# Splitting each load of expert weights by rows, 120 and 8, in an eight-core mixture-of-experts kernel

## The chip, the cores and the metric

The kernel runs on 8 cores of one Trainium2 chip, each core on its own two of the sixteen sequences. The cores exchange nothing. The time is device microseconds of the slowest core, and lower is better.

## What is computed

Embedding with a layer norm, one attention layer of the Nystrom kind (12 heads of 16, 64 landmarks, an inverse by six iterations), and then a soft mixture of 32 experts, each with a two-layer network of width 768 on 32 slots. The expert weights are 37.7 MB in f32, and every core reads all of them. Cut to the part that the change touches:

```python
logits = einsum("bld,des->bles", xn, phin)
d_w, c_w = softmax(logits, over slots), softmax(logits, over experts and slots)
slots = einsum("bld,bles->besd", xn, d_w)
h  = gelu(einsum("besd,edh->besh", slots, w1) + b1)      # w1: 32 x 192 x 768
eo = einsum("besh,ehd->besd", h, w2) + b2                # w2: 32 x 768 x 192
out = einsum("bkd,blk->bld", eo, c_w)
```

## The kernel before, in words

Sequences are two per core, tokens on 128 partitions. The engines run five separate programs that meet at semaphores. The first stage (to about 75 us) is embedding and attention, the second routes tokens to slots (to about 87 us), the third runs the experts, in 16 pairs.

Weights come in 32 loads, one of `w1` and one of `w2` for each pair of experts. A load is a tile of 128 partitions by 2,304 f32 (9,216 bytes in each partition, 1,152 KB in all), contiguous in memory. The host has laid the weights out so that one transfer brings a pair.

The tiles are the ring: 15 buffers (`RING`). Nine of them (`EARLY`) have memory of their own from the start, the other six take over memory of attention tensors, so their first loads wait until those tensors are read (L345 to L369). `place1(p)` and `place2(p)` (L291 to L295) say in which place of the sequence of loads the two weights of pair p come; the buffer is the place modulo 15. All loads are issued on SP's queue, by `load(n)` in L337 to L342, in this order: ids, rows (positions and vectors), then wT, phT, phn, pT (weights of attention and routing, of which wT, phn and pT have 96 rows), loads 0 to 8, loads 9 to 14 as their memory comes free, then the bias tiles b1c and b2t after the attention (L372, L373), then loads 15 to 31, each behind a wait for the PE work that read the same buffer last (L375 to L381), and at the end the two outputs.

Each buffer has one semaphore, `weights_in`. A load adds 16 to it when it has landed, and `loaded(place)` (L297) gives the count that PE waits for: 16 for the first load of a buffer, 32 for the second.

PE's order in the third stage is written out (L1266 to L1281). `hidden(p)` (L1217) waits for its load, then runs 32 matmuls of L1228 and 32 of L1233. `output(q)` (L1237) waits for the loads of its two pairs, then runs 48 matmuls of L1249. One round is two `hidden`, then the `output` of the round before, then a combine (L1264). Loads 28 and 29 are needed by `output(6)`, loads 30 and 31 by `output(7)`, the last. Between the two layers DVE transposes (L953) and adds the bias b1c (L958), and ACT applies gelu (L643). `hidden(0)` starts at about 87 us.

Of the kernel before, what the change touches and what calls it, by code (L numbers as in the profile page):

```python
# [11 lines left out]
P = 128  # L12
# [9 lines left out]
def build(nc, ids_d, tok_w, rows_d, w_qkvT, w_projT, phi, phiT, w1, b1T, w2, b2, out):  # L22
# [19 lines left out]
    WARM0, WARM1, WARM2, WARM3 = 20, 4, 2, 2  # L42
    RING = 15
    EARLY = 9
    EOS = 4
    FIRST_SUM = 4
    assert S == P and B == 2 and C == 192 and R == 64 and EP == 2 and EQ == 4 and EH * SL == 512

    with ExitStack() as ctx:
        def sb(name, shape, dt=F32, where=ctx):  # L50
            return where.enter_context(nc.sbuf_tensor(name, shape, dt))
# [8 lines left out]
        cwT = sb("cwT", [P, NQ, B, P])  # L60
        ring = [sb(f"ring{q}", [P, 3 * HID]) for q in range(EARLY)]

# [17 lines left out]
        rows = one("rows", list(rows_d.shape))  # L80
# [55 lines left out]

        for q in range(EARLY, RING):
            ring.append(sb(f"ring{q}", [P, 3 * HID]))
# [21 lines left out]
        hT = [sb(f"hT{j}", [P, EP, HC, B, SL]) for j in range(4)]  # L160
        eo = [sb(f"eo{j}", [P, B, C]) for j in range(EOS)]
        y = sb("y", [P, B, C])
# [7 lines left out]
        def sem_list(name, n):  # L170
            return [ctx.enter_context(nc.semaphore(f"{name}{k}")) for k in range(n)]
# [7 lines left out]
        weights_in = sem_list("weights_in", RING)  # L179
# [111 lines left out]
        def place1(p):  # L291
            return p if p < 4 else 4 * (p // 2) - 2 + p % 2

        def place2(p):
            return min(4 * (p // 2 + 1), 2 * NPAIR - 2) + p % 2  # L295

        def loaded(place):  # L297
            return weights_in[place % RING], 16 * (place // RING + 1)

        def first_weights(p):  # L300
            return ring[place1(p) % RING][:, :].rearrange("p (a n) -> p a n", a=3)

        def second_weights(p):
            return ring[place2(p) % RING][:, :].rearrange("p (e c n) -> p e c n", e=EP, c=HC)
# [19 lines left out]
        @block.sync  # L324
        def _(sp):
            sp.dma_start(ids[:, :], ids_d).then_inc(ids_in, 16)
            sp.dma_start(rows[:, :], rows_d).then_inc(consts_in, 16)

            sp.wait_ge(tokens_in[0], 16)
            sp.dma_start(wT[:, :, :, 0:C], w_qkvT).then_inc(qkv_weights_in, 16)  # L330
            sp.dma_start(phT[:, :, :], phiT).then_inc(phiT_in, 16)
            sp.dma_start(phn[:, :, :], phi).then_inc(phi_in, 16)
            sp.dma_start(pT[:, :, :], w_projT).then_inc(out_weights_in, 16)

            at = {place1(p): (1, p) for p in range(NPAIR)} | {place2(p): (2, p) for p in range(NPAIR)}

            def load(n):  # L337
                layer, p = at[n]
                if layer == 1:
                    sp.dma_start(first_weights(p), w1[p]).then_inc(weights_in[n % RING], 16)  # L340
                else:
                    sp.dma_start(second_weights(p), w2[p]).then_inc(weights_in[n % RING], 16)  # L342

            for n in range(EARLY):
                load(n)  # L345

            sp.wait_ge(a_residual_bias, 2)
            sp.wait_ge(a_query_landmarks_bd, 2)
            sp.wait_ge(a_key_landmarks_bd, 2)
            sp.wait_ge(a_v_psum, 2)  # L350
            sp.wait_ge(phi_scaled, 1)
            load(EARLY)
            load(EARLY + 1)

            sp.wait_ge(phi_rows, 1)
            sp.wait_ge(a_scores32_psum, 6)
            load(EARLY + 2)

            sp.wait_ge(phi_spread_psum, 2)
            sp.wait_ge(a_kernel2_square_psum, 2)  # L360
            sp.wait_ge(a_kernel32_psum, 2)
            load(EARLY + 3)
            load(EARLY + 4)

            sp.wait_ge(phi_ready, 2 * NK)
            sp.wait_ge(a_residual_v, 2)
            sp.wait_ge(a_w0_psum, 2)
            sp.wait_ge(a_scores1_psum, 4)
            load(EARLY + 5)  # L369

            sp.wait_ge(a_attention_done, 2)
            sp.dma_start(b1c[:, :, :], b1T).then_inc(b1_in, 16)  # L372
            sp.dma_start(b2t[:, :], b2).then_inc(b2_in, 16)  # L373

            for n in range(RING, 2 * NPAIR):  # L375
                layer, p = at[n - RING]
                if layer == 1:
                    sp.wait_ge(x_hidden_psum, p + 1)
                else:
                    sp.wait_ge(x_output_psum, p // 2 + 1)  # L380
                load(n)  # L381
            for l in range(B):
                sp.wait_ge(x_summed, l + 1)
                sp.dma_start(out[l], y[:, l, :]).then_inc(y_out[l], 16)
            for l in range(B):
                sp.wait_ge(y_out[l], 16)
# [132 lines left out]
        def _(act):  # L519
# [139 lines left out]
            def copy_output(q):  # L659

                act.wait_ge(x_output_psum, q + 1)
                if q >= EOS:
                    act.wait_ge(x_combined_psum, B * (q - EOS + 1))
                act.activation(eo[q % EOS][:, :, :], ps[:, OUT_BANKS[q % 2], 0:EP * C].rearrange("p (b n) -> p b n", b=B), ACT.Copy).then_inc(x_output_in_place, 1)
                act.wait_ge(x_output_in_place, q + 1)
                for e in range(EP):
                    for b in range(B):
                        src, dst, j = SL * (2 * e + b), SL * (2 * e + 1 - b), 1 - b
                        last = act.activation(eo[q % EOS][dst:dst + SL, b, :], ps[src:src + SL, OUT_BANKS[q % 2], C * j:C * j + C], ACT.Copy)  # L669
                last.then_inc(x_output, 1)  # L670
# [318 lines left out]
        def _(pe):  # L989
# [227 lines left out]
            def hidden(p):  # L1217

                pe.wait_ge(r_slots, 3 if EP * p < EH else 7)
                pe.wait_ge(r_slots_low, 1)  # L1220
                pe.wait_ge(*loaded(place1(p)))
                w = first_weights(p)
                if p >= 2:
                    pe.wait_ge(x_hiddenT, p - 1)
                for e in range(EP):
                    for b in range(B):
                        for t in range(4):
                            mm(hid_tile(p, e, b, t), xs_high[:, EP * p + e, b, :], w[:, e, HQ * t:HQ * t + HQ],  # L1228
                               start=(b == 0), stop=False)
                for b in range(B):  # L1230
                    for t in range(4):
                        for e in range(EP):
                            last = mm(hid_tile(p, e, b, t), xs_low[64 * e:64 * e + 64, p, b, :],  # L1233
                                      w[64 * e:64 * e + 64, 2, HQ * t:HQ * t + HQ], start=False, stop=(b == B - 1))
                last.then_inc(x_hidden_psum, 1)

            def output(q):  # L1237

                pe.wait_ge(r_slots, 7)
                pe.wait_ge(x_gelu, 2 * (q + 1))  # L1240
                for p in (2 * q, 2 * q + 1):
                    pe.wait_ge(*loaded(place2(p)))
                if q >= 2:
                    pe.wait_ge(x_output, q - 1)
                for e in range(EP):
                    for c in range(HC):
                        for p in (2 * q, 2 * q + 1):
                            rows = slice(64 * (p - 2 * q), 64 * (p - 2 * q) + 64)
                            last = mm(ps[rows, OUT_BANKS[q % 2], C * e:C * e + C], hT[p % 4][:, e, c, :, :].rearrange("p b s -> p (b s)"),  # L1249
                                      second_weights(p)[:, e, c, :], start=(c == 0 and e == 0), stop=(c == HC - 1 and e == EP - 1))  # L1250
                last.then_inc(x_output_psum, 1)
# [8 lines left out]
            def combine(q):  # L1260
                pe.wait_ge(r_combineT, B * EQ * (P // SL))
                pe.wait_ge(x_output, q + 1)
                for b in range(B):
                    mm(ps[:, SUM_BANKS[b], 0:C], cwT[:, q, b, :], eo[q % EOS][:, b, :], start=False, stop=(q == NQ - 1)).then_inc(x_combined_psum, 1)  # L1264

# [63 lines left out]
```

## Time and profile before

| what | value |
|---|---|
| runs shown (median, lowest, highest) | 187.8, 180.67, 189.52 us |
| the profiled execution | 180.67 us |
| its span, slowest core (core 2) | 178.9 us |
| spans of the cores | 172.6 to 178.9 us |
| PE busy | 154.6 us, 86% of the span |
| DMA traffic of the core | 41.47 MB |
| loads of ring tiles | 32, of 1,152 KB |

The span runs from the first to the last instruction of the slowest core; what lies around it is 1.8 us. The profile splits the span into 40 slices and gives busy shares in tenths. The DMA share of a stretch is the mean busy share of the core's 16 DMA engines; it can come out a little over 1 where packets are counted in the stretch in which they begin.

### The profile page before, as it was taken

What the parts mean: (1) busy time and instruction counts of PE and PEld (TensorE: products, weight loads), DVE (VectorE), ACT (ScalarE), POOL (GpSimd) and SP (SyncE); (2) the same over time, 40 slices, a digit from 0 to 9 for tenths busy, and PEclk for the clock granted to TensorE, in tenths of its full rate; (3) what the DMA queues carried; (4) which work ended last, traced back from release to release, by engine and by line L of the source; (5) the groups of instructions that cost most, each with busy time, mean ns of one, the idle gap of its engine ahead of it and who ended that gap; (6) DMA issues with size and microseconds to landing.
All of it is one profiled execution on the core that took longest, in us unless ns stands there. A gap on an engine that the chain in (4) does not pass through costs nothing.

```text
span 178.9 us, 5587 instructions; the slowest of 8 cores (172.6 to 178.9 us)
## 1 busy us (share of the span) xinstructions
PE 154.6 (86%) x2402; PEld 115.3 (64%) x2402; DVE 106.8 (60%) x237; ACT 70.8 (40%) x227; POOL 40.4 (23%) x59
## 2 busy tenths in 40 slices
PE   3938997999799949799899499976979999999991
PEld 3938886977678837643346275844748776676871
DVE  0484877467847822549899999989562170706201
ACT  2005599247466622022634315151434134151531
POOL 5641698165474410040018000000000000000000
PEclk9999999999999995899999999999999999999999
DMA  4499999999999998010059999999999999500001
GB/s 47 130 230 272 348 342 337 335 326 323 319 323 354 311 335 307 12 46 0 4 163 311 309 272 255 304 338 337 336 321 342 332 344 342 216 0 4 4 0 44
DMA packets 6456, 41.47 MB, mean 232 GB/s; under 512 B 832, under 2 KB 1952, under 8 KB 2240
## 3 DMA queue, kind: packets, MB, share of 16 engines
q1 hardware_dynamic: 6336, 40.92, 70.7%
q8 instruction: 19, 0.31, 0.7%
q0 software_dynamic: 96, 0.20, 0.6%
q14 instruction: 5, 0.04, 0.1%
HBM read 40.92 MB, written 0.20 MB: 230 GB/s over the span
## 4 chain that ended last, share of the span: by engine, by line
PE 70%; issue 9%; DMA 8%; POOL 6%; ACT 3%; DVE 2%; SPq 0%; ACTq 0%; POOLq 0%
PE ps L1249 19%; PE ps L1228 13%; PE ps L1233 8%; PE ps L1101 5%; PE ps L1090 4%; DMA phT<-phiT_dram 4%; PE ps L1190 4%; PE ps L1264 3%; PE ps L1200 2%; DMA h<-tok_w_dram,ids 2%; PE ps L1068 2%; POOL phn L462 1%; PE ps L1202 1%; PE ps L1112 1%; PE ps L1117 1%
## 5 line engine op out<-in xcount | busy, mean ns | idle before, releaser
L1249 PE MATMUL ps<-ring,hT 128*64 128x192 f32 x384 | 33.7, 328 | 3.8 <-issue 3.8
L1249 PEld LDWEIGHTS ps<-ring,hT 128*64 128x64 f32 x384 | 27.0, 137 | 10.2 <-issue 6.8
L643 ACT ACTIVATE hT<-hp 128x768 f32<-128x768 f32 x16 | 13.5, 843 | 46.9 <-DVE hp L958 46.9
L953 DVE STREAM_TRANSPOSE hp<-ps 128x768 f32<-128x768 f32 x16 | 15.6, 975 | 23.7 <-PE ps L1233 23.6
L1228 PE MATMUL ps<-ring,xs_high 128*32 128x192 f32 x512 | 25.0, 329 | 1.8 <-issue 1.0
L1228 PEld LDWEIGHTS ps<-ring,xs_high 128*32 128x32 f32 x512 | 15.3, 109 | 10.4 <-issue 6.3
L958 DVE TENSOR_TENSOR hp<-hp,b1c 128x768 f32<-128x768 f32 x16 | 17.3, 1078 | 0.6
L1233 PE MATMUL ps<-ring,xs_low 64*32 64x192 f32 x512 | 15.1, 329 | 1.3 <-issue 1.3
L1101 PE MATMUL ps<-tt,yy 64*64 64x80 f32 (+1 forms) x288 | 12.6, 234 | 3.8 <-issue 3.8
L1101 PEld LDWEIGHTS ps<-tt,yy 64*64 64x64 f32 x288 | 11.2, 142 | 6.0 <-issue 5.1
L965 DVE STREAM_TRANSPOSE cwT<-dw 32x256 f32<-32x256 f32 x32 | 14.0, 436 | 1.0
L994 PE MATMUL ps<-ident 128*128 128x128 f32 x62 | 10.9, 344 | 3.1 <-DMA ids<-ids_dram 3.1
L1090 PE MATMUL ps<-g 64*64 64x80 f32 x288 | 12.3, 232 | 0.7 <-issue 0.7
L1233 PEld LDWEIGHTS ps<-ring,xs_low 64*32 64x32 f32 x512 | 8.0, 106 | 7.3 <-issue 7.0
L994 PEld LDWEIGHTS ps<-ident 128*128 128x128 f32 x62 | 10.3, 255 | 3.4 <-issue 3.4
L1090 PEld LDWEIGHTS ps<-g 64*64 64x64 f32 x288 | 10.9, 133 | 2.0 <-issue 1.7
L792 DVE SCALAR_TENSOR_TENSOR tt<-g,ps 128x240 f32<-128x240 f32 (+1 forms) x24 | 8.5, 368 | 4.9 <-ACT yy L568 4.4
L669 ACT ACTIVATE eo<-ps 32x192 f32<-32x192 f32 x32 | 10.3, 321 | 0.5
L568 ACT ACTIVATE yy<-ps 128x192 f32<-128x192 f32 x24 | 7.9, 330 | 5.8 <-PE ps L1090 4.7
L809 DVE SCALAR_TENSOR_TENSOR g<-wf,ps 128x480 f32<-128x480 f32 x10 | 6.5, 654 | 5.5 <-PE ps L1101 4.2
L575 ACT ACTIVATE e<-ps,m 128x64 f32<-128x64 f32 x24 | 7.2, 316 | 2.8 <-DVE m L822 2.8
L516 POOL TENSOR_TENSOR dw<-lg,fz 128x1024 f32<-128x1024 f32 x2 | 4.5, 2269 | 15.1 <-PE ps L1202 15.1
(144 smaller groups left out, 220.5 us busy)
## 6 DMA issues: line engine op xcount, KB each, us to landing
ring<-w_dram SPq DMA_DIRECT2D x32, 1152.0 KB, 18.3
phT<-phiT_dram SPq DMA_DIRECT2D x1, 768.0 KB, 7.8
phn<-phi_dram SPq DMA_DIRECT2D x1, 768.0 KB, 10.1
rows<-rows_dram SPq DMA_DIRECT2D x1, 576.5 KB, 5.6
wT<-w_qkvT_dram SPq DMA_DIRECT2D x1, 432.0 KB, 4.9
b1c<-b1T_dram SPq DMA_DIRECT2D x1, 192.0 KB, 2.3
out_dram<-y SPq DMA_DIRECT2D x2, 96.0 KB, 1.7
pT<-w_projT_dram SPq DMA_DIRECT2D x1, 144.0 KB, 10.0
```

The lines of the kernel that those rows point to most:

```text
L643: act.activation(hT[p % 4][:, :, :, :, :].rearrange("p e c b s -> p (e c b s)"), hp[p % 2][:, :, :].rearrange("p e n -> p (e n)"), ACT.Gel ...
L669: last = act.activation(eo[q % EOS][dst:dst + SL, b, :], ps[src:src + SL, OUT_BANKS[q % 2], C * j:C * j + C], ACT.Copy)
L792: dve.scalar_tensor_tensor(tt[l][:, pairs(c), n], g[l][:, pairs(c), n], 28.0, pA(l, c)[:, :, n], ALU.mult, ALU.subtract).then_inc(a_T, 1)
L953: dve.transpose(hp[p % 2][:, :, :], ps[:, 2 * (p % 2):2 * (p % 2) + 2, 0:B * HQ]).then_inc(x_hiddenT, 1)
L958: dve.tensor_tensor(blocks, blocks, bc(col(b1c[:, p, :]), [P, EP * B * HC, SL]), ALU.add).then_inc(x_biased, 1)
L965: dve.transpose(cwT[n:n + SL, :, b, SL * r:SL * r + SL], cw[b][SL * r:SL * r + SL, :, :].rearrange("p (q e) s -> p q e s", e=EQ)[:, :, j, ...
L994: mm(where[:, 0:P], ident[:, 0:P], ident[:, 0:P], start=True, stop=True)
L1090: last = mm(half(pA(l, c), q)[:, p, :], state[:, 0:M], state, start=True, stop=True)
L1101: last = mm(half(pZ(k, l), q)[:, p, :], half(yy[l], q)[:, p, :], half(tt[l], q)[:, p, n], start=True, stop=True)
L1228: mm(hid_tile(p, e, b, t), xs_high[:, EP * p + e, b, :], w[:, e, HQ * t:HQ * t + HQ], start=(b == 0), stop=False)
L1233: last = mm(hid_tile(p, e, b, t), xs_low[64 * e:64 * e + 64, p, b, :], w[64 * e:64 * e + 64, 2, HQ * t:HQ * t + HQ], start=False, stop=(b ...
L1249: last = mm(ps[rows, OUT_BANKS[q % 2], C * e:C * e + C], hT[p % 4][:, e, c, :, :].rearrange("p b s -> p (b s)"), second_weights(p)[:, e, c ...
```

## The change

Each load becomes two transfers on the same queue, rows (partitions) 0 to 119 and rows 120 to 127, from the same memory into the same tile. Each adds 16 to the buffer's semaphore, and PE waits for 32 per load instead of 16. Nothing else differs.

```diff
+    TALL = 120
...
         def loaded(place):
-            return weights_in[place % RING], 16 * (place // RING + 1)
+            return weights_in[place % RING], 32 * (place // RING + 1)
...
             def load(n):
                 layer, p = at[n]
-                if layer == 1:
-                    sp.dma_start(first_weights(p), w1[p]).then_inc(weights_in[n % RING], 16)
-                else:
-                    sp.dma_start(second_weights(p), w2[p]).then_inc(weights_in[n % RING], 16)
+                flat = w1[p].rearrange("p a n -> p (a n)") if layer == 1 else w2[p].rearrange("p e c n -> p (e c n)")
+                for rows in (slice(0, TALL), slice(TALL, P)):
+                    sp.dma_start(ring[n % RING][rows, :], flat[rows, :]).then_inc(weights_in[n % RING], 16)
```

## Rows read from the trace of the kernel before

**Rows 1.** The page: engine totals, 40 slices of the span, DMA queues.
```profile
PE 154.6 (86%) x2402; PEld 115.3 (64%) x2402; DVE 106.8 (60%) x237; ACT 70.8 (40%) x227; POOL 40.4 (23%) x59
...
DMA  4499999999999998010059999999999999500001
GB/s 47 130 230 272 348 342 337 335 326 323 319 323 354 311 335 307 12 46 0 4 163 311 309 272 255 304 338 337 336 321 342 332 344 342 216 0 4 4 0 44
...
q8 instruction: 19, 0.31, 0.7%
```

**Rows 2.** Chain that ended last: shares by engine, then pieces (start us, us, what).
```profile
PE 70%; issue 9%; DMA 8%; POOL 6%; ACT 3%; DVE 2%; SPq 0%; ACTq 0%; POOLq 0%
...
63.96 2.56 issue
...
100.10 2.17 issue
...
164.39 4.05 PE ps L1249 x48
168.44 0.85 PE ps L1264 x4
169.29 4.08 PE ps L1249 x48
```

**Rows 3.** Waits of PE, 86 to 160 us: total us, times, longest.
```profile
PE ps L1249 <- issue: 3.8, 3, 2.2
PE ps L1233 <- issue: 1.3, 2, 1.0
PE ps L1228 <- issue: 1.0, 1, 1.0
```

**Rows 4.** Tile ring on SP, one load at a time: loads 0, 8, 14, 15, 31.
```profile
L340 SPq DMA_DIRECT2D ring<-w_dram x1: 607/607/607, 9.4 to 9.4; - x1
DMA to landing us min/median/max: 13.2/13.2/13.2
...
L342 SPq DMA_DIRECT2D ring<-w_dram x1: 537/537/537, 14.6 to 14.6; - x1
DMA to landing us min/median/max: 37.5/37.5/37.5
...
L340 SPq DMA_DIRECT2D ring<-w_dram x1: 327/327/327, 57.1 to 57.1; - x1
DMA to landing us min/median/max: 15.6/15.6/15.6
...
89.49 0.33 SPq L340 DMA_DIRECT2D ring<-w_dram  x1
...
L342 SPq DMA_DIRECT2D ring<-w_dram x1: 328/328/328, 137.3 to 137.3; - x1
DMA to landing us min/median/max: 19.0/19.0/19.0
```

**Rows 5.** Transfers of 96 rows: KB and us to landing; timeline of pT's issue.
```profile
phn<-phi_dram SPq DMA_DIRECT2D x1, 768.0 KB, 10.1
pT<-w_projT_dram SPq DMA_DIRECT2D x1, 144.0 KB, 10.0
...
8.97 0.42 SPq L333 DMA_DIRECT2D pT<-w_projT_dram  x1
```

**Rows 6.** Windows of core 2; last columns: granted clock, DMA share, GB/s.
```profile
15.00:16.00 1.00, 1.00 (x12) 1.00 (x11) 0.38 (x1) 0.34 (x2) 0.10 (x1) 1.00 0.89 221
...
15.00:18.00 3.00, 2.44 (x21) 2.17 (x20) 0.59 (x2) 2.34 (x12) 0.10 (x1) 1.00 0.98 246
18.00:20.00 2.00, 2.00 (x18) 1.94 (x17) 1.37 (x3) 1.92 (x11) 1.01 (x2) 1.00 1.05 375
30.00:40.00 10.00, 10.00 (x202) 8.31 (x202) 5.83 (x14) 4.18 (x11) 3.80 (x6) 1.00 1.01 331
40.00:50.00 10.00, 8.58 (x186) 7.07 (x184) 7.24 (x16) 6.43 (x32) 5.11 (x6) 1.00 1.00 321
```

**Rows 7.** First uses and landing of b1c; window of the lower clock.
```profile
74.99 0.33 SPq L372 DMA_DIRECT2D b1c<-b1T_dram  x1
b1c<-b1T_dram SPq DMA_DIRECT2D x1, 192.0 KB, 2.3
L958 DVE TENSOR_TENSOR hp<-hp,b1c x2: 1659/1920/2182, 94.0 to 97.1; 128x768 f32<-128x768 f32 x2
...
66.50:73.00 6.50, 6.49 (x65) 5.46 (x66) 1.01 (x4) 1.14 (x3) 0.00 (x0) 0.50 0.67 249
```

## Prediction, made before the changed kernel was run

> **What bounds the kernel now.** I read the page's totals first. PE is busy for 86% of the span, while the DMA engines are full in two blocks of slices with a hole between them [rows 1]. The chain that ended last says whose time counts: 70% of it is PE, 9% "issue", 8% DMA [rows 2]. The DMA share of the chain is the start-up (ids, tokens, phT); no piece of it from 40 us on is a weight transfer. From 87 us the chain is PE in program order, hidden layers (L1228, L1233) and output layers (L1249), and its last big step is the output of the last pair block at 169.29 us. PE does wait inside this stretch, in pieces such as 2.17 us at 100.10 us, but the view of waits books them as "issue", some in the middle of a run of matmuls where the program has no wait: 6.1 us between 86 and 160 us [rows 2, 3]. So weights are early, and the question is by how much.
>
> Loads of weights, followed singly [rows 4]: load 0 lands at 9.4 + 13.2 = 22.6 us, load 8 at 14.6 + 37.5 = 52.1, load 14 at 57.1 + 15.6 = 72.7. The queue is shared and in order, and pT, the transfer ahead of load 0, lands at 8.97 + 10.0 = 19.0 us [rows 4, 5]. So the first fifteen loads take (72.7 - 19.0)/15 = 3.58 us each. Load 15 can only be issued at 89.49 us, when hidden(0) has freed its ring buffer, and load 31 lands at 137.3 + 19.0 = 156.3 us: 17 loads in 66.8 us, 3.93 us each. Load 31 is needed by the L1249 run that starts at 169.29 us. It is 13 us early. The first block has 16.8 us between 72.7 and 89.5 us.
>
> **The slack as a pace.** If a load took T us, the first block would end at 19.0 + 15T and load 31 would land, at the earliest, 17T after 89.49 us. The end is untouched while 17T <= 169.29 - 89.49, so T <= 4.69 us, and while 15T <= 70.5, so T <= 4.70 us. Both stretches give the same limit. A load is 1,179,648 bytes, so 4.69 us is 252 GB/s. Below that pace the loads run without a gap from 19 us to the end, and each microsecond of T costs 32 us of time.
>
> **The change, part by part.** The bytes, the rows, the ring and PE's instructions stay.
>
> *32 more issues on SP.* One issue occupied SP for 0.33 to 0.61 us in the rows shown [rows 4]. Nine more at the start move load 8's issue from 14.6 to about 20 us, but its data would not start before load 7's, near 48 us, so the queue's backlog covers them. Later SP waits for ring buffers with loads still queued (19.0 us from issue to landing for load 31), and two issues cost 0.3 to 0.6 us per load under that cover. Without it: 17 x 0.6 = 10 us at the most, over the whole second block. I take zero.
>
> *The semaphores.* A count of 32 in place of 16 adds no wait instruction; PE's wait ends when the slower of the two parts is in. Zero.
>
> *The shape of the transfer.* This is the term that decides. 128 rows are eight for each of 16 engines. 120 rows are not a multiple of 16. I assume equal shares of eight rows, which use fifteen engines, and that the 8-row part puts one row each on eight of these. Then one engine idles and eight carry nine rows. No transfer in this trace has such a row count, so I bound the rate by the nearest rows. From below: the rate stays what it is in the steady stretches, 331 and 321 GB/s [rows 6], and only the ninth row counts: 9/8 x 3.58 = 4.0 us. From above: the one other shape here that does not fill 128 rows is that of phn and pT, 96 rows, which follow each other between about 14 and 18 us. In 15 to 18 us the engines are as full as ever (share 0.98), yet move 246 GB/s, and 221 in the first of these microseconds; as soon as the queue is back to 128-row loads, at 18 to 20 us, it is 375 GB/s at a share of 1.05 [rows 5, 6]. Full engines and fewer bytes mean that each packet takes longer; the shape is the difference that I see. At 221 GB/s, 16/15 for the engine lost and 9/8 for the ninth row give 5.34 x 1.2 = 6.4 us.
>
> I go by 246 GB/s, the nearest in kind: transfers of full-width rows, on some of the partitions, in full engines. That is 15.4 GB/s per engine; nine rows of 9,216 bytes take 5.4 us and eight take 4.8. Engines with eight rows can run ahead by the loads in the queue, those with nine set the landing, and their rivals for memory thin out meanwhile: T = 5.1 us.
>
> The Trainium skill ("DMA: Bandwidth & Descriptors", section "Why a DMA increments its semaphore by 16 and not by 1") says that a transfer runs on the largest number of engines, up to 16, that divides the slowest dimension of both sides: 120 rows would get 15 and 8 rows 8, and no run here shows it yet. By that rule alone, at today's rate per packet, the load would take the 4.0 us of the lower bound and the time would not change.
>
> *The sum.* Load 14 lands at 19.0 + 15 x 5.1 = 95.5 us. b1c and b2t (216 KB, issued at about 75 us) are queued behind it and land at about 96.4 instead of 77.3. The first use of b1c, the DVE addition of L958, began at 94.0 us [rows 7], so it is 2.4 us late; this falls into the 2.17 us that PE already loses at 100.10 us, and I count nothing. Loads 15 to 31 then take 17 x 5.1 = 86.7 us, to 183.1 us: ring buffers are free by then (load 31 was issued at 137.3 us). The L1249 run of 169.29 us starts at 183.1, 13.8 us late. The run of 164.39 us is late too, inside this delay (its load 29 lands at 172.9), and PE idles some microseconds ahead of both. After the 2.56 us wait at 63.96 us the granted clock was 0.50, the lower level of 1.2 GHz, for 66.5 to 73 us [rows 2, 7]. If the last run, 4.08 us, falls into such a stretch it costs 4 us more, if not nothing; I take 2. Span 178.9 + 13.8 + 2 = 194.7 us; the profiled execution took 180.67 us around its span, 1.8 more: **197 us**, 9% over that execution. The median shown is 187.8 us, with runs from 180.67 to 189.52; the profiled one is the lowest, and I reckon from it.
>
> **Rivals.**
> *The slack hides it.* If T stays under 4.69 us, everything lands in time and the answer is no change, about 181 us. For it: the lower bound of 4.0 us, and that the 375 GB/s stretch shows engines able to run above the average, which the eight loaded ones could use when others idle. Against: 96-row transfers already ran at 246 GB/s, under the 252 of the limit, on 16 engines and without a ninth row. This decides at T = 4.69 us.
> *Engines meet at one port.* If a share of eight rows in sequence makes two engines write the same entry of SBUF all the time, the 375 GB/s of the best stretch [rows 6] is halved to 187, T is 6.3 us, with the ninth row 7.1: 178.9 + 32 x (6.3 - 4.69) + 1 + 2 + 1.8 = 235 us, up to 261. For it: the drop to 221 GB/s. Against: it stayed above 187. The Trainium skill ("SBUF — State Buffer", section "Door 1: The DMA port swizzle") has partitions n and n + 32 on one port, which would pair engine 0's rows with engine 4's in this way; the rows of 96-row transfers agree in direction, not with a full half.
> *Faster: PE's instruction fetch.* The "issue" pieces occur while weights flow and not after 160 us, where the chain has none in PE's runs. If the idle engine is the one that brings instructions, the 6.1 us go: 174.6 us. For it: only that the queue "instruction" exists [rows 1]; against: one engine in 16, and it decides only if T stays under 4.69 us.
>
> **Numbers.** Forecast (T from 4.8 to 6.3) 0.57; slack hides it 0.24; port 0.13; instruction fetch 0.06. A measurement of this kernel can tell about 2%. Slower by over that: 0.57 + 0.13 = 0.70; within: 0.24; faster: 0.06. The forecast's own range is 185 to 235 us. The range from 178 to 235 takes in the hidden case and leaves out the larger part of the port rival and the last.
>
> **What would show it.** Right: the DMA slices stay full with no hole near 75 to 89 us, at 220 to 250 GB/s; PE waits for DMA ahead of the last two L1249 runs; loads take about 5.1 us each. Wrong: the hole remains and the last load lands before 169 us. The clock term: a granted 0.50 late in the span.

## The result and the profile after

The changed kernel takes 217.63 us (median of 13 runs, 215.47 to 219.34), the kernel before 184.09 us (13 runs, 180.67 to 191.33). The ratio is 1.193, with a 95% interval of 1.183 to 1.203: slower by a fifth, where 9% was forecast. The first view is the page of the profiled execution: 40 slices, queues, the chain.

```profile
span 216.3 us, 5619 instructions; the slowest of 8 cores (200.7 to 216.3 us)
...
DMA  4699999999999999996899999999999999964101
GB/s 89 162 246 221 192 198 206 204 215 218 208 220 220 211 214 213 212 206 151 189 201 218 214 216 213 225 220 220 223 224 206 231 228 223 228 185 136 29 0 36
...
q1 hardware_dynamic: 6560, 40.93, 82.6%
...
PE 48%; DMA 32%; issue 9%; POOL 4%; DVE 3%; SPq 1%; ACT 1%; ACTq 0%; POOLq 0%
```

The hole in the DMA slices between 72 and 89 us [rows 1] is gone; a smaller one is left, two slices of 0.6 and 0.8 between 97 and 108 us. Elsewhere the engines are full from 11 to 189 us, at some 215 GB/s in place of 330, for the same bytes. DMA is 32% of the chain in place of 8% [rows 2], 20% the weights and 10% the late b1c. In this execution two cores had a lower granted clock than the others; executions disturbed in this way stay out of the ratios, and single steps are read in a second execution of the same kernel, e12 (span 214.1 us on core 1). There, the end of the chain, then SP's issue of load 15 and of the bias tile, then PE's waits that the view calls issue and those for weights, and PE's row of the page:

```profile
97.11 1.51 PE ps L1228 x32
...
160.32 42.25 DMA ring<-w_dram
202.57 0.24 issue
202.82 5.64 PE ps L1249 x48
```
```profile
8.71 0.42 SPq L334 DMA_DIRECT2D pT<-w_projT_dram  x1
...
85.03 0.36 SPq L372 DMA_DIRECT2D b1c<-b1T_dram  x1
...
99.53 10.48 SPq L342 DMA_DIRECT2D ring<-w_dram  x7
```
```profile
pT<-w_projT_dram SPq DMA_DIRECT2D x1, 144.0 KB, 12.2
b1c<-b1T_dram SPq DMA_DIRECT2D x1, 192.0 KB, 14.4
```
```profile
PE ps L1090 <- issue: 6.6, 3, 3.2
PE ps L1249 <- issue: 6.4, 4, 3.8
PE ps L1233 <- issue: 6.3, 2, 3.5
PE ps L1249 <- DMA ring<-w_dram: 4.7, 2, 4.1
PE ps L1101 <- issue: 4.7, 2, 2.6
PE ps L1228 <- issue: 3.5, 2, 2.4
...
PE ps L1264 <- issue: 0.4, 1, 0.4
```
```profile
PE 167.9 (78%) x2402; PEld 124.2 (58%) x2402; DVE 106.9 (50%) x237; ACT 71.2 (33%) x227; POOL 40.4 (19%) x59
```

The last output layer waits for its weights until 202.57 us, where it started at 169.29 before [rows 2]. But the chain names only what ended last. PE waited for weights for 4.7 us in all; it came to that layer at 198.7 us, 29 us later than before, and hardly any of that for want of weights. Of the 35.2 us that this core's span has over the 178.9 us of before, 17.1 are longer waits of PE's own (27.9 us, the issue rows, against 10.8: 6.1 of [rows 3], 4.5 between 36 and 80 us, 0.2 of L1020). 13.3 are longer busy time (167.9 against 154.6 us, at a mean granted clock of 0.917 against 0.981), and 4.7 are the waits for weights. On the eight cores the waits for weights are 0.3 to 4.7 us, PE's own 21.1 to 27.9, where the cores of the kernel before have 8.1 to 10.8.

pT lands at 8.7 + 12.2 = 20.9 us. b1c stands behind load 14 and lands at 99.4, so the first fifteen loads took about (99.4 - 20.9)/15 = 5.2 us each. Load 15 was issued at 99.5 and load 31 landed at 202.6: 103.1/17 = 6.06 us each. Before, these were 3.58 and 3.93 us. That the second block is the slower one holds for this core alone: on the other seven the first block took 5.7 to 6.1 us per load, and from pT's landing to the last load all eight cores need 5.3 to 5.8 us. `hidden(0)` begins at 97.1 us instead of 87: that is PE's own delay, not the weights'. Load 15 is issued 14.5 us after b1c in both kernels (74.99 and 89.49, 85.03 and 99.53), so the ten microseconds arise before the attention ends.

### The profile page after: what moved, and what is told of

It reads as the page before. It is cut to its first block, busy times and chain, and to the rows that moved or that the text cites. A ratio compares the mean times of both kernels' runs of the same rounds, so it can differ in the third digit from the quotient of the medians.

```text
span 216.3 us, 5619 instructions; the slowest of 8 cores (200.7 to 216.3 us)
## 1 busy us (share of the span) xinstructions
PE 176.3 (82%) x2402; PEld 130.1 (60%) x2402; DVE 105.3 (49%) x237; ACT 70.9 (33%) x227; POOL 39.7 (18%) x59
## 4 chain that ended last, share of the span: by engine, by line
PE 48%; DMA 32%; issue 9%; POOL 4%; DVE 3%; SPq 1%; ACT 1%; ACTq 0%; POOLq 0%
DMA ring<-w_dram 20%; PE ps L1249 13%; DMA b1c<-b1T_dram 10%; PE ps L1101 6%; PE ps L1090 6%; PE ps L1228 6%; PE ps L1233 4%; DMA rows<-rows_dram 2%; PE ps L1011 2%; PE ps L1112 2%; PE ps L1068 1%; PE ps L1117 1%; PE ps L994 1%; SPq L342 1%; PE ps L1077 1%
## 5 line engine op out<-in xcount | busy, mean ns | idle before, releaser
L1249 PE MATMUL ps<-ring,hT 128*64 128x192 f32 x384 | 43.5, 391 | 9.7 <-DMA ring<-w_dram 5.3
L1249 PEld LDWEIGHTS ps<-ring,hT 128*64 128x64 f32 x384 | 33.7, 164 | 19.2 <-issue 13.7
L1228 PE MATMUL ps<-ring,xs_high 128*32 128x192 f32 x512 | 27.5, 362 | 3.7 <-DVE hp L953 3.0
L1228 PEld LDWEIGHTS ps<-ring,xs_high 128*32 128x32 f32 x512 | 16.3, 118 | 13.6 <-issue 7.8
L1233 PE MATMUL ps<-ring,xs_low 64*32 64x192 f32 x512 | 17.1, 362 | 2.9 <-issue 2.9
L1101 PE MATMUL ps<-tt,yy 64*64 64x80 f32 (+1 forms) x288 | 14.3, 253 | 6.0 <-issue 6.0
L1090 PE MATMUL ps<-g 64*64 64x80 f32 x288 | 14.6, 256 | 5.1 <-issue 5.1
L1101 PEld LDWEIGHTS ps<-tt,yy 64*64 64x64 f32 x288 | 12.8, 158 | 8.4 <-issue 7.4
L1090 PEld LDWEIGHTS ps<-g 64*64 64x64 f32 x288 | 13.2, 155 | 6.4 <-issue 6.2
L958 DVE TENSOR_TENSOR hp<-hp,b1c 128x768 f32<-128x768 f32 x16 | 15.3, 959 | 0.6
L664 ACT ACTIVATE eo<-ps 128x384 f32<-128x384 f32 x8 | 3.9, 490 | 21.5 <-PE ps L1249 21.5
L669 ACT ACTIVATE eo<-ps 32x192 f32<-32x192 f32 x32 | 10.3, 321 | 0.5
```

The source lines that it names most:

```text
L958: dve.tensor_tensor(blocks, blocks, bc(col(b1c[:, p, :]), [P, EP * B * HC, SL]), ALU.add).then_inc(x_biased, 1)
L1090: last = mm(half(pA(l, c), q)[:, p, :], state[:, 0:M], state, start=True, stop=True)
L1101: last = mm(half(pZ(k, l), q)[:, p, :], half(yy[l], q)[:, p, :], half(tt[l], q)[:, p, n], start=True, stop=True)
```

## The experiments

Where enough runs allow an interval, the ratio to the kernel before comes with it; else the lowest remaining runs of both on one chip are compared. For the pace I use one number throughout, the engine time per row of 9,216 bytes: DMA share x 16 engines x 40 us, over the bytes moved between 110 and 150 us, on the slowest core. The queue row of the kernel before (packets, MB, share of 16 engines), and that of the changed kernel, e12:

```profile
q1 hardware_dynamic: 1605, 13.17, 98.6%
```
```profile
q1 hardware_dynamic: 1017, 7.94, 94.8%
```

Before: 0.986 x 640 us / (13.17 MB / 9,216) = 0.44 us. Changed: 0.948 x 640 / (7.94 MB / 9,216) = 0.70 us. By the same reckoning the eight cores of e12 lie between 0.60 and 0.70 us (236 to 201 GB/s) in this stretch, those of the kernel before between 0.44 and 0.45. So an engine needs 1.4 to 1.6 times as long for the same bytes, and the share stops at 0.95 of 16 engines, 15/16 being 0.94. The Trainium skill's rule on the number of engines ("DMA: Bandwidth & Descriptors", section "Why a DMA increments its semaphore by 16 and not by 1"), 15 for 120 rows, agrees with this share. By itself the lost engine would cost nothing: nine rows of 0.44 us are 4.0 us per load, under the limit of 4.69.

**Is it the number of transfers, the engines lost, or the shares of rows?**

e1 keeps two transfers per load, but cuts by columns:

```diff
-                for rows in (slice(0, TALL), slice(TALL, P)):
-                    sp.dma_start(ring[n % RING][rows, :], flat[rows, :])...
+                for cols in (slice(0, 1152), slice(1152, 2304)):
+                    sp.dma_start(ring[n % RING][:, cols], flat[:, cols])...
```


> Each load is still two transfers, but both have all 128 rows (the two column halves, 4,608 bytes in a row). Theory A, 'shape': a transfer of 128 rows keeps the engines apart, any other share of rows makes them disturb each other, so each packet takes longer. It expects no change against the kernel before: ratio 0.98 to 1.02, about 330 GB/s and DMA share 1.0 in the steady stretches, 3.6 us per load. Theory B, 'fewer engines': the loss is the idle sixteenth engine and the ninth row; it expects the same as A here. Theory C, 'count': two transfers and two completions per load are the cost; it expects the time of the changed kernel, ratio 1.15 to 1.2, about 215 GB/s.

Measured: lowest run 183.27 us against 184.59, no change. Its queue row:

```profile
q1 hardware_dynamic: 3139, 12.85, 97.4%
```

0.974 x 640 / (12.85 MB / 9,216) = 0.45 us. Twice the transfers, completions and packets cost nothing: theory C falls.

e2 sets `TALL = 112`, so that all 16 engines have eight rows (seven and one).

> The parts have 112 and 16 rows, both multiples of 16, so all 16 engines have work and each has seven rows and one, eight in all. Theory A, shape, expects a DMA share near 1.0 but packets that take 550 to 650 ns instead of about 400 on average, some 230 GB/s, 5.1 us per load and a ratio of 1.08 to 1.18. Theory B, fewer engines, expects the kernel before: 330 GB/s, ratio 0.98 to 1.02. Theory C, count, expects 1.15 to 1.2.

Measured: lowest run 204.24 us against 184.59, 1.11.

```profile
q1 hardware_dynamic: 1238, 9.19, 100.4%
```

The share is back at 1.0, nobody carries a ninth row, and a row still takes 1.004 x 640 / (9.19 MB / 9,216) = 0.64 us. Theory B falls as the main cause. On no core of this run does PE wait for weights: on the slowest, PE's own waits are 24.5 us and its busy time is 165.3.

e3 sets `TALL = 64`, two like halves.

> Two halves of 64 rows; 16 engines with four rows in each part, eight in all, and the two parts are alike. Theory A, shape, expects a slow stream, 190 to 250 GB/s at a share near 1.0, and a ratio of 1.1 to 1.3; if rows n and n + 32 go through one entry of SBUF, engines e and e + 8 of one part always share it. Theory B expects 330 GB/s and a ratio of 0.98 to 1.02; theory C 1.15 to 1.2.

Measured: 209.82 us against 184.59, 1.14.

```profile
q1 hardware_dynamic: 1177, 8.69, 101.0%
```

0.69 us per row, and again no wait for weights on any core, with 29.2 us of PE's own on the slowest. Every cut by rows that was tried pays, with all engines busy or not; a cut by columns does not. Theory A, the share of rows, stands.

e4 leaves out the 8-row part of loads 15 to 31:

```diff
+                    if n < RING or rows.start == 0:
                         sp.dma_start(ring[n % RING][rows, :], flat[rows, :])...
```


> As the changed kernel, but the 8-row part is left out for loads 15 to 31 (these tiles keep eight rows of the weights that lay there before, so part of the expert weights is not the right one). The 120-row part stays. If the ninth row alone is what the 8-row part costs, the second block goes from about 5.3 us a load to 8/9 of it, 4.7 us: some 10 us less time, ratio to the kernel before 1.10 to 1.14. If four engines meet on one entry in the 8-row part, it costs two to three packets' time, and the ratio falls to 1.03 to 1.08. If the 8-row part costs nothing, the ratio stays at 1.17 to 1.2. In every case the DMA share of the second block stays near 0.94, fifteen of sixteen engines.

Measured: 208.73 us against 184.59, 1.13, beside 1.18 to 1.19 with the part.

```profile
q1 hardware_dynamic: 999, 8.18, 90.6%
```

The difference, 9 to 11 us, is about what the ninth row alone would give (17 x 0.65 us = 11 us). It is a lower bound of the part's cost: in this run the last output layer no longer waits for weights, PE is the later one. A row still takes 0.906 x 640 / (8.18 MB / 9,216) = 0.65 us, so the 120-row part is slow without the other.

**Which side disturbs?** e6 pads the rows in memory (host layout, 320 unused f32 behind each row; the transfers read 2,304 of 2,624).

> The changed kernel with 1,280 unused bytes behind each row of the weights in memory, so that consecutive rows lie 10,496 bytes apart instead of 9,216; what arrives is the same. Theory A1, 'the writing side': engines with consecutive rows write to the same entry of SBUF; the addresses in memory don't matter. It expects the changed kernel's numbers: 205 to 225 GB/s, packets of some 640 ns, a ratio of 1.15 to 1.2. Theory A2, 'the reading side': consecutive rows make the engines read the same part of memory; another pitch spreads them otherwise. It expects a clear move of the pace, most likely up to 280 GB/s or more and a ratio of 1.0 to 1.08.

Measured: ratio 1.180, 1.171 to 1.188.

```profile
q1 hardware_dynamic: 1053, 8.21, 90.0%
```

0.900 x 640 / (8.21 MB / 9,216) = 0.65 us, among the 0.60 to 0.70 of e12's cores; the pace does not move. With this one other pitch the place of the rows in memory is not it. That points to the writing side, by exclusion only: nothing here shows it.

The next two cut still finer, into transfers of 16 and of 32 rows (`for r in range(0, P, 16)` and `32`, all rows on 16 engines, eight rows each in the sum).

> Each load is eight transfers of 16 rows: all 16 engines, one row each per transfer, eight in all. Theory A1, the writing side: two engines at one entry of SBUF give packets of about twice the time; in 16 consecutive rows groups of four engines would share an entry (four neighbouring rows), so packets should take three to four times as long as alone, 1.1 to 1.4 us, the steady stretch gets 95 to 130 GB/s, a load 9 to 12 us, and the kernel takes 310 to 410 us. Rival A3, any share of rows other than that of a 128-row transfer costs the same factor: packets of 600 to 680 ns, 215 to 245 GB/s, 200 to 225 us.

> Each load is four transfers of 32 rows, two rows for each of 16 engines, eight in all. Theory A1: two neighbouring engines share an entry all the time, as in the halves of 64 rows: packets of 600 to 680 ns, 210 to 235 GB/s, 205 to 220 us. Rival A3 expects the same; a cost that grows with the number of transfers (four in place of two) would show as less than 200 GB/s here and still less at 16 rows.

e14: ratio 1.136, 1.094 to 1.178, 0.68 us per row, as the halves. e13: lowest run 236.4 against 183.93, 1.285. Its cores differ; the queue rows of core 2, the slowest, and of core 3:

```profile
q1 hardware_dynamic: 1262, 5.82, 102.4%
...
q1 hardware_dynamic: 2042, 8.75, 100.8%
```

1.024 x 640 / (5.82 MB / 9,216) = 1.04 us on core 2, 0.68 us on core 3. The three to four times of theory A1 are not there, and in this stretch one core pays no more than in e14; the fixed factor of A3 isn't there either, as other cores pay more. The Trainium skill ("SBUF — State Buffer", section "Door 1: The DMA port swizzle") gives four neighbouring partitions, and those 32 further on, one port. Pairs of engines that meet there could explain the 0.64 to 0.69 us of e2, e3 and e14, but no run shows the pairs; that groups of four should be as bad as four to one, e13 does not bear out. Why the rows slow down stays open.

**What follows from the slow stream?** Theory D, in the expectations below, takes PE's own waits for fetches of its instructions, held up by packets of weights on the same engines. e8 issues b1c and b2t on GpSimd's queue, so that they don't stand behind loads 9 to 14:

```diff
-            sp.dma_start(b1c[:, :, :], b1T).then_inc(b1_in, 16)
-            sp.dma_start(b2t[:, :], b2).then_inc(b2_in, 16)
...
             pool.wait_ge(a_attention_done, 2)
+            pool.dma_start(b1c[:, :, :], b1T).then_inc(b1_in, 16)
+            pool.dma_start(b2t[:, :], b2).then_inc(b2_in, 16)
```


> The changed kernel with b1c and b2t issued on GpSimd's queue, so that they don't stand behind loads 9 to 14. If the late bias tile costs what DVE waits for it (4.1 us on core 0, more on others), the ratio falls from 1.19 to 1.16 or 1.17. If the stream of weights sets the end, loads 15 to 31 land when they did, and the ratio stays at 1.18 to 1.2; b1c then lands within 8 us in place of 22.

Measured: 1.181, 1.174 to 1.188, against 1.186 (1.170 to 1.203) of e12, although b1c lands 10.3 us after its issue, not within the 8 us expected, instead of 14 to 23 on the cores of e12. The late bias tile is not what sets the end.

e9 and e10 split only the early (`n < RING`) or only the late loads.

> Loads 0 to 14 are split 120 and 8, loads 15 to 31 are whole. The early loads have 16.8 us of slack before and need about 15 x 5.4 us from 19 us on, to 100 us; the late ones then take 3.9 us each, 66 us, and land by 167, before PE wants them. Theory D, fetch, expects PE's own waits in attention to grow all the same (from 4.7 to about 10 us between 36 and 80 us) and the granted clock to fall after the longer ones, some 8 to 12 us in all, a ratio of 1.04 to 1.07, although PE never waits for weights. If only late weights cost time, the ratio is 0.99 to 1.02.

> Loads 0 to 14 are whole, loads 15 to 31 are split. They start at about 89.5 us and take 17 x 5.4 us, to 181 us, where 169 was wanted: 12 us late by the pace alone. With the fetch waits of the late half, which lie inside that delay, a ratio of 1.06 to 1.08. If the early split only takes up slack, this run shows the whole cost, 1.17 to 1.19.

e9: 1.052, 1.038 to 1.066, as theory D had it. PE's waits between 36 and 80 us, total us, times, longest, in e9:

```profile
PE ps L1090 <- issue: 7.3, 3, 3.0
PE ps L1101 <- issue: 5.7, 2, 3.1
```

13.0 us, where the same view of the kernel before has 4.5, and `hidden(0)` starts at 96.6 instead of 87.1 us. The eight cores have 7.7 to 13.0 us there, before 4.2 to 4.9. No PE step waits for weights: the early half costs 5%, most of it by the time PE loses ahead of `hidden(0)`. e10: lowest run 209.79 against 184.21, 1.14, twice what I expected. Its issue of load 15, and the end of its chain:

```profile
94.05 0.71 SPq L342 DMA_DIRECT2D ring<-w_dram  x2
```
```profile
152.68 44.07 DMA ring<-w_dram
196.75 0.25 issue
197.00 6.28 PE ps L1249 x48
```

(196.75 - 94.05)/17 = 6.04 us per load, not 5.4: the late block is slow by itself. As in e12, PE waits little for it (5.7 us) and has more waits of its own (19.7 us) and more busy time (170.7 us). The two halves, 5% and 14%, make up the whole.

e7 takes the weights away from the kernel before, in the late half.

```diff
-            for n in range(RING, 2 * NPAIR):
-                ...
-                load(n)
```


> The kernel before without loads 15 to 31: the second half of the expert layers computes with the weights that lie in the ring, so these results are not the reference's; PE's instructions are the same. No weights move after about 72 us. Theory D, fetch, expects PE's issue waits between 86 and 160 us to go from 6.1 us to below 1.5, and a ratio of 0.955 to 0.975. The rival, that the waits belong to PE's instruction stream alone, expects 5 to 7 us there and a ratio of 0.99 to 1.01.

Measured: 0.980, 0.973 to 0.987, a little less gain than expected, but each of its four runs (179.4 to 180.7 us) is below each of the kernel before (182.5 to 184.8). PE's own wait between 86 and 160 us:

```profile
PE ps L1248 <- issue: 0.2, 1, 0.2
```

0.2 us on every core, in place of 6.1 [rows 3] and 3.5 to 6.1 on the cores of the kernel before, as theory D said: these waits exist because weights flow. e5 keeps all weights and shortens the packets, four column quarters per load.

> Each load is four transfers of all 128 rows and a quarter of the columns (2,304 bytes in a row). Theory D, 'fetch': PE's waits that the view calls issue are its instruction fetches (16 KB each, on the same engines), and each waits behind packets of weights, so it grows with the time of one packet; shorter packets shorten it. It expects PE's issue waits to fall from 10.8 us (before) and 8.4 us (column halves) to 5 to 7 us, a stream still above 300 GB/s, and a ratio of 0.97 to 0.99. The rival, that these waits have nothing to do with the packets' time, expects 10 us of waits and a ratio of 0.99 to 1.02, and if 128 issues on SP or the shorter packets cost, up to 1.04.

Measured: 0.986, 0.978 to 0.994, by two runs only; the medians of all runs are alike (184.2 and 183.9 us), so a gain over the kernel before is not settled. PE's own waits in e5, whole span:

```profile
PE ps L1102 <- issue: 2.8, 1, 2.8
...
PE ps L1234 <- issue: 0.9, 1, 0.9
PE ps L1091 <- issue: 0.7, 1, 0.7
...
PE ps L1250 <- issue: 0.6, 2, 0.3
```

With 0.2 us of L1021 that is 5.2 us, from 10.8 before. But this is the core with the least: the eight have 5.2 to 10.4 us (mean 7.7), before 8.1 to 10.8 (mean 9.6). On most cores the drop is smaller than theory D expected (5 to 7 us). The row time is 0.45 us, so the quarters cost the stream little. That the waits are instruction fetches is argued, not shown: the 16 KB packets of the instruction queue fall into the same stretches, as here between 115 and 117 us of the kernel before, just ahead of PE's 1.0 us wait at 116.77 us.

```profile
q1 hardware_dynamic: 78, 0.59, 98.8%
q8 instruction: 1, 0.02, 2.7%
```

e11 has the 120 and 8 split and column halves at once.

> Rows split 120 and 8 as in the changed kernel, and each part also in two column halves, so packets have half the bytes. The pace of the stream should stay near 5.3 us per load (fifteen engines, nine rows), so if the stream sets the end the ratio stays at 1.16 to 1.2, though PE's issue waits fall from about 20 us to 12 to 16. If the fetch waits set it, the ratio falls to 1.08 to 1.13.

Inconclusive: runs from 202.34 to 210.05, the lowest 1.10 of before; PE's own waits hardly fell (16.3 to 23.5 us on its cores, where 12 to 16 were expected and e12 has 21.1 to 27.9), which speaks against the length of a packet as their main cause, and SP's issues became part of the chain (9.6%). e12 is the changed kernel again:

> The changed kernel itself, beside the others on one chip: 215 to 219 us, a ratio of 1.17 to 1.2, a steady stretch of 205 to 225 GB/s at a share of 0.94.

Measured: 1.186, 1.170 to 1.203; 201 GB/s between 110 and 150 us, a little under the range.

## Why the prediction was right and wrong

*The slack as a pace*: the limit of 4.69 us held for the stream, which in e12 and e10 ends after PE, so that the last output layer waits for it. Two things were missing. Load 15 waits for `hidden(0)`, which leaves the smaller hole. And the limit belongs to a PE that is on time: in e2 PE is itself late, and at 232 GB/s (5.1 us per load) its chain holds no wait for weights.

*Issues and semaphores at zero*: right, by e1, which has the same number of both.

*The shape of the transfer*: this step failed in its size. I took T = 5.1 us from 246 GB/s of a 96-row stretch three microseconds long, which gave an engine 15.4 GB/s, 0.60 us per row. On the slowest core of e12 the first block ran at 5.2 us, the second at 6.06, with 0.70 us per row; over both blocks the eight cores need 5.3 to 5.8. The mechanism was the one read there: transfers with another share of rows hold full engines longer. Of the 19.4 us between the forecast span (194.7) and e12's (214.1), 17 x (6.06 - 5.1) = 16.3 us are this term, as the stream's account has it. The upper bound of 6.4 us holds this pace by luck: it counts the lost engine twice, since nine rows at 221/16 = 13.8 GB/s take 6.0 us. Cores differ, too: between 30 and 60 and between 110 and 150 us core 1 moved 235 and 201 GB/s, core 3 moved 216 and 236, and I reckoned with one pace for all. Why they differ is not settled.

*"PE's instructions stay"*: a second step failed here, a term that I put at nothing. The slow stream also delays PE (e9 for the early half, e7 for the opposite case), which waits 27.9 us of its own on e12's slowest core instead of 10.8 and runs at a lower mean granted clock. So PE came to the last layer only at 198.7 us (169.29 before), and weights in time would have saved at most the 4.7 us that it waited for them, an estimate from that one wait row. e2 shows what the forecast pace alone gives: 5.1 us per load, no wait for weights, and a span of 202.5 us, not 194.7. In the changed kernel the stream and PE are late by nearly the same amount; the sum above follows the stream alone.

*The start of the second block*: 96.4 us forecast, 99.5 measured, the other 3.1 us. I let PE reach `hidden(0)` at its old time; it came 10 us later, through its own waits (e9). That the queue's end at load 14 had nearly the same date on this core was luck, and hid most of this mistake.

*b1c at nothing*: right for the end of the kernel (e8). *The clock at 2 us*: the last L1249 run took 5.64 instead of 4.08 us, 1.6 more, at a mean granted clock of 0.72, between the two levels, where it was 1.00 before. But the clock also fell elsewhere, to 0.917 on average on that core against 0.981 before.

*The rivals*: "the slack hides it" fell with the pace. "Engines meet at one port" was too strong at a full half, and e13 does not follow its arithmetic. "Instruction fetch" looked at PE's own waits, which are a large part of the result, but had the wrong sign: an idle engine did not relieve them, they grew, from 10.8 us to 18.5 on the slowest core of the first execution and 27.9 on that of e12. That they are fetches is not shown.

## What to carry to other kernels

Keep a bulk load at all 128 partitions and cut it, where it must be cut, by columns: here the row cut cost 11 to 29%, the column cut nothing. Turn slack into a pace (bytes over the time to the next need) and compare that with the rate of the nearest transfer shape, but take the rate from the longest stretch there is, since each tenth of a microsecond counts as often as there are loads. When the stream gets slower, look also at what else it delays: PE's unexplained "issue" waits grew in every run with a row cut and went away without weights (e7). And when a chain ends in a long transfer, ask how long the engine really waited for it: here 4.1 us of 42.25.

## What was not expected of the hardware

A row of 9,216 bytes takes an engine 0.44 us in 128-row transfers and, on the slowest cores, 0.64 to 0.70 us in transfers of 112, 120, 64 or 32 rows, with the other memory pitch of no effect; in 16-row transfers 0.68 to 1.04 us, by core. PE's own waits between 86 and 160 us went from 6.1 to 0.2 us without weight traffic. Over the span they went from 8.1 to 10.8 us on the cores of the kernel before to 21.1 to 27.9 on those of e12, with the same instructions.
